# Phase-coded attention: another order of the blocks of one turn on TensorE, ScalarE and VectorE

### What does this kernel compute?

```python
h = h + _L0_attn_ref(_layernorm(h, axis=-1), ...)

def _L0_attn_ref(x, kw1, kb1, kw2, kb2, qw1, qb1, qw2, qb2, vw, vb):
    def _encode_phase(x, w1, b1, w2, b2):
        h = jnp.tanh(jnp.einsum('bld,ed->ble', x, w1) + b1)
        return jnp.tanh(jnp.einsum('bld,kd->blk', h, w2) + b2) * PI
    key_phase = _encode_phase(x, kw1, kb1, kw2, kb2)
    query_phase = _encode_phase(x, qw1, qb1, qw2, qb2)
    value = jnp.einsum('bld,ed->ble', x, vw) + vb
    mem_real = jnp.cumsum(cos(key_phase) * value, axis=1)   # per phase and feature
    mem_imag = jnp.cumsum(sin(key_phase) * value, axis=1)
    retrieved = jnp.sum(mem_real * cos(query_phase) + mem_imag * sin(query_phase), axis=2)
    return retrieved / jnp.sqrt(positions * K)
```

### What does the change do?

The blocks and their contents stay as they are; only their places in the turn move. On TensorE the turn begins with scores and center in place of the hidden layer, and the four retrievals stand further apart. On ScalarE the square comes first. On VectorE the first mask comes first, the second fold is done one turn later, and the fourth mask stands ahead of the product `xn`.

```diff
@@ tensor engine
                 def step(i, k):
                     n, m, r = i, i - 1, i - 2
                     has_n, has_m, has_r = exists(n, NT), exists(m, NT), exists(r, NT)
-                    if has_m:
-                        hidden(m, 0)
                     if has_r:
                         scores(r, 0)
                     if has_n:
                         center(n)
                     if has_m:
-                        angles(m, 0)
+                        hidden(m, 0)
                     if has_r:
                         retrieve(r, 0)
                         scores(r, 1)
+                    if has_m:
+                        angles(m, 0)
                     if has_n:
                         variance(n)
-                    if has_m:
-                        values(m)
                     if has_r:
                         retrieve(r, 1)
                         scores(r, 2)
                     if has_m:
+                        values(m)
+                    if has_r:
+                        retrieve(r, 2)
+                        scores(r, 3)
+                    if has_m:
                         hidden(m, 1)
                     if has_r:
-                        scores(r, 3)
+                        retrieve(r, 3)
                     if has_m:
                         angles(m, 1)
-                    if has_r:
-                        retrieve(r, 2)
-                        retrieve(r, 3)
@@ scalar engine
+                    if has_n:
+                        act.wait_ge(centered_ready, n + 1)
+                        act.activation(square[:, :, :], norm[:, :, 0:HALF], ACT.Square).then_inc(square_ready, 1)
                     if has_m:
                         hidden(m, 0)
                     if exists(u, NT):
                         waves(u, 1)
-                    if has_n:
-                        act.wait_ge(centered_ready, n + 1)
-                        act.activation(square[:, :, :], norm[:, :, 0:HALF], ACT.Square).then_inc(square_ready, 1)
                     if has_m:
                         phases(m, 0)
@@ vector engine
+                    if has_r:
+                        masked(r, 0)
                     if exists(r - 1, NT):
                         stream(r - 1, 1)
                     if has_r:
-                        masked(r, 0)
+                        fold(r, 1)
+                        masked(r, 1)
                     if has_m:
                         fold(m, 0)
                     if has_r:
-                        masked(r, 1)
+                        masked(r, 2)
+                        stream(r, 0)
                     if has_m:
                         dve.wait_ge(v_made, m + 1)
...
                     if has_r:
-                        stream(r, 0)
-                        masked(r, 2)
+                        masked(r, 3)
                     if has_n:
                         dve.wait_ge(rstd_ready, n + 1)
...
-                    if has_r:
-                        masked(r, 3)
-                    if has_m:
-                        fold(m, 1)
```

### Where does the old version spend its time?

The page is one execution under the profiler, slowest core; times in us unless marked ns, Lnnn a source line. Parts: engine busy times, 40 slices in busy tenths (PEclk is TensorE's granted clock), DMA queues, the critical chain, the costliest instruction groups (busy, mean ns, idle before and its releaser), DMA issues. The chain is left out here.

```text
span 1659.7 us, 28433 instructions
## 1 busy us (share of the span) xinstructions
PE 1407.3 (85%) x9260; PEld 745.6 (45%) x9260; DVE 912.9 (55%) x2818; ACT 846.3 (51%) x1413; POOL 352.8 (21%) x354
## 2 busy tenths in 40 slices
PE   2745545989997899995899886999889989999998
PEld 1311113944447744442555554444366634343343
DVE  4231111179993388875677773444356646666665
ACT  1233221147771177775787774777544424444443
POOL 7777770000000000002000004444265400000000
PEclk9755555989998999997999997999989979999999
DMA  5789993210001200002000000111100000000000
GB/s 78 47 74 55 53 54 31 87 30 2 1 1 49 62 1 2 1 1 80 1 2 2 2 2 23 48 48 48 39 0 0 0 1 20 26 20 26 20 25 28
DMA packets 61341, 45.16 MB, mean 27 GB/s; under 512 B 10042, under 2 KB 54211, under 8 KB 61112
## 3 DMA queue, kind: packets, MB, share of 16 engines
q1 hardware_dynamic: 54840, 37.25, 12.7%
q0 software_dynamic: 6400, 6.57, 5.8%
HBM read 21.96 MB, written 6.81 MB: 17 GB/s over the span
## 5 line engine op out<-in xcount | busy, mean ns | idle before, releaser
L526 POOL DMA_INDIRECT e_rows<-in_item_emb_dram,e_ids x200 | 189.0, 945 | 63.3 <-issue 60.0
L846 ACT ACTIVATE f_g<-f_pf,gelu_b 128x400 f32<-128x400 f32 x256 | 131.6, 595 | 22.1 <-PE f_pf L790 22.1
L708 PE MATMUL c_po<-region,toep 100*100 (+3 forms) x1024 | 122.3, 281 | 16.0 <-PEq L95 6.7
L1651 ACT ACTIVATE x_hm<-x_pf,x_b 128x512 f32<-128x512 f32 x100 | 68.7, 687 | 120.1 <-PE x_pf L1577 119.5
L708 PEld LDWEIGHTS c_po<-region,toep 100*100 100x100 f32 (+1 forms) x1024 | 118.8, 177 | 19.6 <-issue 19.5
L1705 DVE TENSOR_SCALAR x_hm<-x_pf,x_b 128x512 f32<-128x512 f32 x100 | 75.1, 751 | 75.2 <-PE x_pf L1577 70.2
L1003 POOL TENSOR_TENSOR a_wbase<-a_wbase,ident 128x128 f32<-128x128 f32 x2 | 1.2, 613 | 520.9 <-DMA a_wbase<-in_r_base_dram 520.9
L891 DVE BATCH_NORM_STATS2 f_stats<-conv_out 100x6 f32<-100x64 f32 x512 | 108.6, 220 | 0.0
L790 PE MATMUL f_pf<-f_z,d1c 64*64 64x400 f32 x1024 | 106.2, 532 | 2.7 <-ACT f_z L854 2.7
L653 DVE TENSOR_TENSOR e_y<-e_centered,e_rstd 128x512 f32<-128x512 f32 x25 | 17.3, 692 | 153.1 <-ACT e_rstd L167 153.1
L1577 PE MATMUL x_pf<-x_xn,x_w1c 64*128 64x512 f32 x400 | 101.2, 625 | 0.0
(11 more groups left out here) (255 smaller groups left out, 3082.9 us busy)
## 6 DMA issues: line engine op xcount, KB each, us to landing
toep<-lag_kernels SPq DMA_DIRECT2D x32, 314.1 KB
region<-e_x SPq DMA_DIRECT2D x100, 64.0 KB, 7.3
out_dram<-x_outs SPq DMA_DIRECT2D x25, 256.0 KB, 2.0
r_wa<-expert_w SPq DMA_DIRECT2D x64, 64.5 KB, 1.9
r_wb<-expert_w SPq DMA_DIRECT2D x64, 64.5 KB, 1.8
e_rows<-in_item_emb_dram,e_ids POOLq DMA_INDIRECT x200, 7.4
expert_w<-in_r_w_dram SPq DMA_DIRECT2D x1, 2193.0 KB, 7.7
e_dft<-in_dft_dram SPq DMA_DIRECT2D x1, 315.6 KB
```

Source lines behind the costliest of these rows:

```text
L526: pool.indirect_dma_start(rows[:, t % SLOTS, q * HID:(q + 1) * HID], None, D["item_emb"], bass.IndirectOffsetOnAxis(ap=ids[:, token:token ...
L708: mm = pe.matmul(po[k][bank][0:NJ, (2 * po_par + ch) * NB:(2 * po_par + ch + 1) * NB], toep[0:rows, k, 2 * bank + ch, a:a + SEQ - 1:2], G. ...
L846: act.activation(g[:, n % 2, 2 * ck + par, :], pf[2 * ck + par][:, 0:COLS], ACT.Gelu, bias=G.gelu_b[:, layer, ck:ck + 1]).then_inc(gelu_do ...
L1651: act.activation(hm[:, 0, ck, :], pf[0][ck % 2][:, :], ACT.Relu, bias=b1[:, ck:ck + 1]).then_inc(relu0, 1)
```

### How fast was the old version?

| What | Value |
|---|---|
| Median of 3 runs | 1655.79 us (1655.44 to 1660.02) |
| The profiled execution itself | 1661.63 us |
| Its span in the trace | 1659.7 us |
| Attention, first center block to last turn's end, in the trace | about 767 to 1005 us |
| TensorE (PE) busy, whole span | 1407.3 us (85%) |
| VectorE (DVE) busy | 912.9 us (55%) |
| ScalarE (ACT) busy | 846.3 us (51%) |
| GpSimd (POOL) busy | 352.8 us (21%) |

### What was predicted before the run?

TensorE was taken as tightest, though not full, with its waits to be won: at most 1.3 us a turn, about 0.4 us coming back, a gain near 0.95 us, 13 us over 14 turns. Forecast 1643 us, range 1635 to 1651.

### Did it help?

The kernel now needs 1.2% less time.

The changed kernel took 1637.47 us (median of 4 runs, 1635.83 to 1639.25), the kernel before 1655.62 us in the same series. The ratio is 0.9875, with a 95% interval from 0.9858 to 0.9892: faster by 18 us. The profiled execution took 1638.2 us, with a span of 1636.3 us.

The account below looks back on a forecast made before the run.

Parts of the forecast that it names:

- That TensorE bounds the stage and its waits can be won: Attention phase: TensorE is tightest, busy 45.17 of 50 us, but not full, so waiting on the order of work can be won.
- The two waits named: TensorE's attention turn: fourth scores wait 0.42 us after the third mask, last retrieval 0.90 us for its mask behind `xn`.
- That nothing else gets cheaper: Attention turn: the new order was followed with the old durations, leaving a gain of at most 1.3 us a turn.
- What is waited for again: TensorE in the new attention turn: some waiting comes back along one chain, about 0.4 us.
- the chain it named: Values, the 1.29 us addition, second hidden block, its tanh, second angles, next turn's first scores; TensorE waits about 0.4 us.
- The sum: Attention turn: from 13.58 us to 12.6 us, a gain near 0.95 us; over 14 turns 13 us.
- the two ends of the stage: Partial turns at both ends of attention, outside the 14 turns that have all three streams: worth nothing.
- The way to the other side: ScalarE's sine waits for the later second fold: 1.5 us shift, 0.6 us lost a turn, 1664 us; slower had chance 0.07.

### Why the prediction named the right waits and made the gain too small

The main cause of the 18 us: TensorE waits less in each turn of the attention stage. With its products repeated behind the stage and run without any wait, a turn takes 11.93 us in the old order and 11.72 us in the new. In the kernels it took 13.56 us and 12.26 us. So waiting fell from 1.63 us to 0.54 us a turn, 1.09 of the 1.30 us that a turn got shorter, and the other 0.21 us is products that follow each other closer.

- **That TensorE bounds the stage and its waits can be won: right.** It was busy 45.17 of 50 us before and 48.87 after, at a granted clock of 1.00 both times, and the turn followed.
- **The two waits named, the fourth scores for the third mask and the last retrieval for its mask behind `xn`: right, and they were nearly all the waiting there was.** The first is gone, of the second 0.19 us are left. Their size was the step that failed. The prediction took them from the idle times shown, 0.42 and 0.90 us, and called their sum of 1.3 us the most that could be gained. By the distances from start to start, set against the same products without waits, they cost 0.50 and 1.10 us, and the whole old turn held 1.63 us of waiting. The idle time shown is less than what a wait costs, since a block's row in the profile ends later than the next block can start: a hidden block's row lasts 0.90 us, where the block behind it can start after 0.83 us, and the rows of two retrievals last 0.80 us each, where both in a row take 1.33 us.
- **That nothing else gets cheaper: wrong, by 0.21 us a turn.** The prediction moved the blocks with their old durations, without saying why they should keep them. Values right behind scores cost 0.18 us less than in their old neighbourhood. Why these neighbours fit closer, no run here shows.
- **What is waited for again, estimated at 0.4 us: a little low.** 0.54 us are left. Of these 0.20 us stand in front of the second angles, which wait for the tanh, and 0.11 us in front of the next first scores, which wait for the sine; both lie on the chain it named. The 0.19 us in front of the last retrieval, which waits for its mask, do not.
- **The sum.** 1.3 us of waiting less 0.4 us were to make a turn of 12.6 us, 0.95 us shorter; measured were 1.63 less 0.54 us of waiting and 0.21 us of closer products, a turn of 12.26 us, 1.30 us shorter. That this equals the 1.3 us called the most that could be gained is chance: it is made up of other terms. Thirteen distances between turns sum to a gain of 17.0 us, where fourteen turns were to give 13, and the two ends of the stage, called worth nothing, another 3.0 us in the two traces. Of those, 1.8 us lie in the first turns, which scatter by more than that between kernels (27.6 to 30.7 us over six traces); whether the order has a share in them stays open.
- **The way to the other side, the second fold a turn later as a danger: wrong.** With the fold put back in its old place the changed kernel takes 1652.69 us and a turn of 13.12 us, since the fold then waits for the phases in front of the first mask. Its new place is worth 0.86 us a turn. In the changed kernel itself the sine shows no wait for that fold: in the turn that starts at 875.18 us the fold ends at 878.27 and the sine starts at 878.38, with no idle time in front of it.

The gain can't be ascribed to one move. With the fourth mask moved ahead of `xn` alone, the kernel before stays where it was (ratio 0.9993, 0.9981 to 1.0006): TensorE began its turn with the block that needs `xn`, and waited 1.06 us for that in place of 0.90 us for the mask. In the changed kernel scores and center stand in front of that block, and `xn` is done 0.9 us before it starts. And with `xn` put back ahead of the mask in the changed kernel, the last retrieval waits 2.30 us and the kernel takes 1701.63 us, 2.7% more than before the change. What TensorE's new order is worth without VectorE's, and what the square's earlier place on ScalarE adds, no run here shows.

### What carries over to other kernels?

Where engines work through fixed orders, a wait is gone only if every engine's next block has cover, so look what the freed engine needs next before you move a block: one move alone may only rename the wait. Price waits by the distance of starts against the same blocks run without waits, not by the idle time shown. And try the orders of the busiest engine's blocks without waits as well: here the order alone was worth 0.21 us a turn.

### What did the runs show of the hardware that was not expected?

**A wait can cost its own length again through the clock.** With `xn` ahead of the fourth mask in the changed kernel, TensorE stood still for 2.30 us once a turn. After the first such waits the turns were still 14.15 us long; then the granted clock fell from 1.00 to a mean of 0.76 (860 to 900 us) and the turn grew by another 2.92 us to 17.07 us, with the scores behind the wait at 1.32 us in place of 0.76. In the kernel before, with 1.63 us of waiting a turn in two pieces, the longer 1.10 us, the clock stayed at 1.00. The Trainium skill, page "TensorE: Matmul & The Clock Gate", section "HAM oscillation — how this bites in real kernels", tells of a kernel that waits in each turn of its loop and starts each next turn at the lower clock. The trace here agrees, by that clock of 0.76 and those 1.32 us, though the waits the page tells of are longer than 2.30 us.

**A VectorE instruction is held up beside GpSimd.** In the first turns GpSimd adds up the expert tables as soon as their transfer has landed, and one VectorE instruction gets caught; which one differs between the traces. The kernel before, VectorE and then GpSimd:

```profile
773.07 6.93 DVE L1242 TENSOR_TENSOR a_xn<-region,a_rstd 64x400 f32<-64x400 f32 x4 [4.92 <-ACT a_rstd L1164]
```

```profile
774.89 9.44 POOL L1007 TENSOR_TENSOR expert_w<-expert_w,a_wbase 128x2193 f32<-128x2193 f32 x2
```

The changed kernel, VectorE and GpSimd:

```profile
770.28 2.66 DVE L1245 TENSOR_TENSOR a_xn<-region,a_rstd 64x400 f32<-64x400 f32 x4 [4.92 <-ACT a_rstd L1164]
...
772.59 9.10 POOL L1007 TENSOR_TENSOR expert_w<-expert_w,a_wbase 128x2193 f32<-128x2193 f32 x2
...
778.45 4.08 DVE L1202 SCALAR_TENSOR_TENSOR a_folded<-a_phase,a_vec 128x800 f32<-128x800 f32 x1 [5.51 <-ACT a_phase L1135]
```

The four multiplies of `xn` took 6.93 us in the one kernel and 2.66 us in the other, where they were nearly done when GpSimd began; there the fold was caught instead and took 4.08 us against 1.05 us elsewhere, ending 0.8 us after GpSimd. In the kernel before, `xn` ended at 780.00, 0.4 us after the first of GpSimd's two additions. The Trainium skill, page "SBUF — State Buffer", section "Who interferes with whom", says that the two engines share a pair of ports as an exclusive lock; a fold that ends only after GpSimd's instruction agrees with that. That it was the ports, no run here shows by itself. These differences are why the first turns of the stage are a poor place to read small gains from.
